# Two-layer graph convolution with residual layer norm: earlier factors in the last phase's steps, another order of work at the beginning, other buffers for destination rows

**Profile.** How to read it: one execution, slowest core, us unless ns; L and a number is a source line. 1 busy time by engine, 2 the same in 40 slices (tenths; PEclk the granted TensorE clock), 3 DMA queues, 4 the chain that set the end, 5 groups by cost and what they waited for, 6 DMA issues and landing times.

```text
span 2979.3 us, 54466 instructions
## 1 busy us (share of the span) xinstructions
PE 2867.0 (96%) x18457; PEld 2583.0 (87%) x18457; DVE 2303.6 (77%) x4050; ACT 1953.8 (66%) x2994; POOL 1778.7 (60%) x1437
## 2 busy tenths in 40 slices
PE   7999999999999999999999999999999989888895
PEld 6999999999999999999888888888888877777774
DVE  6777877777787777777678888888888867777774
ACT  5666666666666666666677777777777745555554
POOL 5666666766666666666556666666666624444444
PEclk8999999999999999999999999999999999999998
DMA  4555555556555555555445555554555556666652
GB/s 152 170 195 175 187 188 172 185 172 199 173 185 185 169 189 172 195 180 179 145 137 167 180 183 182 169 173 169 178 183 183 178 199 223 215 216 216 212 209 106
DMA packets 274123, 539.63 MB, mean 181 GB/s; under 512 B 39979, under 2 KB 167374, under 8 KB 274074
## 3 DMA queue, kind: packets, MB, share of 16 engines
q1 hardware_dynamic: 223898, 439.17, 44.2%
q0 software_dynamic: 50176, 99.91, 9.6%
HBM read 310.16 MB, written 231.91 MB: 182 GB/s over the span
## 4 chain that ended last, share of the span: by engine, by line
PE 75%; DVE 7%; ACT 6%; issue 6%; POOL 4%; DMA 1%; SPq 0%; DVEq 0%; ACTq 0%; POOLq 0%
PE pair L910 34%; PE pair L921 32%; PE pair L901 10%; ACT o L574 3%; DVE stats L631 2%; DVE mean L772 2%; ACT pair L557 2%; DVE xe_lo L778 2%; ACT h_hi L561 2%; POOL xb L373 1%; POOL xe L414 1%; POOL slots L402 1%; DVE mv L638 1%; DMA xn<-h_tab 0%; DVE nb L645 0%
## 5 line engine op out<-in xcount | busy, mean ns | idle before, releaser
L485 ACT ACTIVATE pair<-pair,bias 128x512 f32<-128x512 f32 x784 | 515.6, 664 | 654.2 <-PE pair L910 654.2
L618 DVE TENSOR_TENSOR h_lo<-pair,h_hi 128x1024 fp32r<-128x1024 f32 x392 | 478.7, 1221 | 323.8 <-ACT h_hi L487 322.9
L373 POOL TENSOR_TENSOR xb<-xn,b_row 128x1024 f32<-128x1024 f32 x196 | 469.5, 2396 | 328.6 <-DVE y L625 312.3
L921 PE MATMUL pair<-w_hi,h_hi 128*128 128x256 f32 x1960 | 562.7, 287 | 25.1 <-DVE h_lo L837 16.7
L921 PE MATMUL pair<-w_lo,h_hi 128*128 128x256 f32 x1960 | 557.6, 285 | 0.0
L921 PE MATMUL pair<-w_hi,h_lo 128*128 128x256 f32 x1960 | 557.4, 284 | 0.0
L497 ACT ACTIVATE o<-y,nb,rs 128x256 f32<-128x256 f32 x784 | 407.5, 593 | 93.3 <-DVE nb L645 89.8
L390 POOL DMA_INDIRECT xe<-in_x_dram,idx x392 | 382.8, 976 | 138.7 <-issue 96.7
L625 DVE TENSOR_TENSOR y<-pair,xb 128x1024 f32<-128x1024 f32 x245 | 298.6, 1219 | 199.1 <-ACT o L574 104.7
L467 POOL DMA_INDIRECT out_dram<-o,idx x196 | 235.7, 1202 | 327.2 <-ACT o L574 278.8
L921 PEld LDWEIGHTS pair<-w_hi,h_hi 128*128 128x128 f32 x1960 | 378.6, 193 | 49.1 <-DVE h_lo L837 36.1
(11 more groups left out here) (116 smaller groups left out, 6363.4 us busy)
## 6 DMA issues: line engine op xcount, KB each, us to landing
xn<-in_x_dram SPq DMA_DIRECT2D x196, 512.0 KB, 4.1
out_dram<-o SPq DMA_DIRECT2D x196, 512.0 KB, 4.6
seg<-seg_tab SPq DMA_DIRECT2D x49, 512.0 KB, 6.4
xdb_tab<-xdb SPq DMA_DIRECT2D x49, 512.0 KB
h_tab<-src_h SPq DMA_DIRECT2D x49, 512.0 KB
h_tab<-dst_h SPq DMA_DIRECT2D x49, 512.0 KB, 5.1
run_tab<-run SPq DMA_DIRECT2D x49, 512.0 KB, 5.1
xn<-run_tab SPq DMA_DIRECT2D x49, 512.0 KB, 4.1
```

The costliest lines, as they stand in the source:

```text
L373: nc.gpsimd.tensor_tensor(xb[:, b], xn[:, u], b3_row[:, :].unsqueeze(1).to_broadcast([P, S, D]), ALU.add).then_inc(xb_ok, 1)
L485: nc.scalar.activation(ps[:, k], ps[:, k], ACT.Relu, bias=bias[:, n, k:k + 1]).then_inc(hf_ok[n], 1)
L618: nc.vector.tensor_tensor(h_lo[:, h], ps[:, :, :], h_hi[:, h].bitcast(f32), ALU.subtract).then_inc(hlo_ok[n], 1)
L921: ins = nc.tensor.matmul(ps[:, s // 2, s % 2 * D:(s % 2 + 1) * D], a[:, k, s * P:(s + 1) * P], wx[:, w, k], start=first, stop=end)
```

**Starting point.**

| what | value |
|---|---|
| median of 3 runs | 2983.49 us (2982.53 to 2984.09) |
| the profiled execution | 2981.34 us, span 2979.3 us |
| TensorE busy | 2867.0 us, 96% of the span |
| VectorE, ScalarE, GpSimd busy | 77%, 66%, 60% |
| mean granted TensorE clock | 0.989 of full speed |
| TensorE busy, 100 to 1000 us | 900.0 of 900 us |
| TensorE busy, 2420 to 2940 us | 470.68 of 520 us |

**Computes.**

```python
def _sage_conv(x, src, dst, W_l, b_l, W_r):
    msgs = x[src]
    agg = segment_sum(msgs, dst, num_segments=N_NODES)
    deg = segment_sum(ones(E), dst, num_segments=N_NODES)
    mean = agg / maximum(deg, 1.0)[:, None]
    return mean @ W_l + b_l + x @ W_r
h = relu(_sage_conv(x, src, dst, W1_l, b1, W1_r))
h = relu(_sage_conv(h, src, dst, W2_l, b2, W2_r))
out = layernorm(x + h @ W3 + b3)
```

**Change tried.** In each step of the last phase the factors (reciprocal of the standard deviation, and mean times it) of edges j-3 move on VectorE from the step's end to just ahead of the means. The destination rows of that phase are loaded into dst_h and xdb, which are idle by then, instead of into two slots of xn, and the first loads are issued two to three groups earlier. At the beginning the second tile of x is loaded from ScalarE's queue; the third tile is turned and split ahead of the main loop; the mask is stored and loaded as soon as it is there, apart from the degrees; the low parts of the last two weights and the small biases are made later; and the cleared carry of the second running-sum buffer moves to the turn of the phases.

```diff
+        hd = (dst_h[:, :, :], xdb[:, :, :])
...
-            sp.dma_start(xn[:, 1], rows(x, 1)).then_inc(x_in[1], 16)
...
             def load_hd(j, b):
                 if early(j, 2):
-                    sp.wait_ge(xt_ps, (NG - 1 + j) * K)
-                    sp.wait_ge(xb_ok, NG - 1 + j)
+                    sp.wait_ge(dst_out, 16 * NE)
+                    sp.wait_ge(xdb_out, 16 * NE)
                 after(sp, c_hd_ps, (j - 1) * K)
-                sp.dma_start(xn[:, 2 + b], slots_of(h_tab, j)).then_inc(c_hd_in[b], 16)
+                sp.dma_start(hd[b], slots_of(h_tab, j)).then_inc(c_hd_in[b], 16)
...
+                        if part == "first" and u == 1:
+                            sp.wait_ge(prep, PREP_SAME)
+                            for h in range(2):
+                                sp.dma_start(seg_tab[:, 0, h * 256:(h + 1) * 256], same[h:Q:2, :]).then_inc(seg_out, 16)
+                            sp.wait_ge(seg_out, 32)
+                            sp.dma_start(seg[:, 0], seg_row(0, 0)).then_inc(mask0_in, 16)
...
                     if part == "first" and u == 1:
                         sp.wait_ge(prep, PREP_RDEG)
                         for h in range(2):
-                            sp.dma_start(seg_tab[:, 0, h * 256:(h + 1) * 256], same[h:Q:2, :]).then_inc(seg_out, 16)
                             sp.dma_start(seg_tab[:, 1, h * 256:(h + 1) * 256], rdeg[h:Q:2, :]).then_inc(seg_out, 16)
                         sp.wait_ge(seg_out, 64)
-                        load_seg(0)
+                        sp.dma_start(seg[:, 1], seg_row(0, 1)).then_inc(seg_in, 16)
...
+                    if part == "last" and u == 0:
+                        load_hd(0, 0)
+                        load_hd(1, 1)
+                    if part == "last" and u == 1:
+                        load_run(0, 0)
                     if part == "last" and u == 2:
-                        load_run(0, 0)
                         load_run(1, 1)
-                        load_hd(0, 0)
                     if part == "last" and u == 3:
-                        load_hd(1, 1)
                         load_mask(NE - 1, (NE - 1) % 2)
...
             gather(0, 0, xs_ps, xs_in)
+            own_rows(1)
             gather(0, 1, xd_ps, xd_in)
-            own_rows(1)
...
+            act.dma_start(xn[:, 1], rows(x, 1)).then_inc(x_in[1], 16)
...
+            high_x(2, 0, pair[3])
             nc.scalar.copy(w_hi[:, X3:], w_raw[:, X3:]).then_inc(w_hi_ok, 1)
...
             low_h(1, 0, 1, pair[1])
+            low_x(2, 0, pair[3])
             link(nc.vector.tensor_tensor(same, p_dst, p_prev, ALU.is_equal))
...
-            low_x(2, 0, pair[0])
             dve.wait_ge(w_hi_ok, 3)
-            low_w(X3, 5)
+            low_w(X3, X1L)
...
                 assert done[0] == PREP_RDEG
-                for b in range(2):
-                    if b:
-                        dve.wait_ge(seg_out, 64)
-                    nc.vector.memset(run[:, b, :, G - 1:G], 0.0).then_inc(carry_ok, 1)
+                nc.vector.memset(run[:, 0, :, G - 1:G], 0.0).then_inc(carry_ok, 1)
...
             def sum_up(a, ps):
-                dve.wait_ge(seg_in, 16 * (a + 1))
                 if early(a, 1):
-                    dve.wait_ge(carry_ok, 2)
+                    dve.wait_ge(mask0_in, 16)
+                    dve.wait_ge(carry_ok, 1)
+                else:
+                    dve.wait_ge(seg_in, 16 * (a + 1))
...
             def average(a):
                 dve.wait_ge(run_ok, (a + 1) * K)
+                if early(a, 1):
+                    dve.wait_ge(seg_in, 16)
...
                     if part == "first" and u == 1:
                         degrees()
-                        small_biases()
...
                     if part == "turn" and u == 0:
+                        dve.wait_ge(seg_out, 64)
+                        nc.vector.memset(run[:, 1, :, G - 1:G], 0.0).then_inc(carry_ok, 1)
                         choose(0)
...
+                    if part == "first" and u == 1:
+                        small_biases()
+                        low_w(X1L, 5)
...
                 else:
                     low_second(j - 1, 1 - b)
+                if early(j, 3):
+                    if j:
+                        factors_rows(NG - 3 + j, (NG - 3 + j) % 2)
+                else:
+                    factors_edges(j - 3, 1 - b)
                 if left:
                     means(j + 1, 1 - b)
                     low_hd(j + 1, 1 - b)
...
-                if early(j, 3):
-                    if j:
-                        factors_rows(NG - 3 + j, (NG - 3 + j) % 2)
-                else:
-                    factors_edges(j - 3, 1 - b)
                 if not left:
...
-                    turn(pair[0], xn[:, 2 + b], k).then_inc(c_hd_ps, 1)
+                    turn(pair[0], hd[b], k).then_inc(c_hd_ps, 1)
...
             ins.then_inc(turned_pre, 1)
+            turn_rows(0, 2, pair[3])
...
-                    if not (part == "last" and u >= 2):
+                    if not (part == "last" and u >= 2) and not (part == "first" and u == 0):
                         pe.wait_ge(hlo_ok[0], g + 1)
                         turn_rows(i + (u + 2) // U, (u + 2) % U, pair[u])
...
+                        pe.wait_ge(w_ok, 4)
                         pe.wait_ge(hlo_ok[1], g)
...
-                    if not (part == "last" and u >= 2):
+                    if not (part == "last" and u >= 2) and not (part == "first" and u == 0):
                         pe.wait_ge(xlo_ok, g + 3)
```

More of the change, by code:

```diff
@@ L127, in build @@
             "xb_ok", "y_ok", "stats_ok", "mv_ok", "sd_ok", "rs_ok", "nb_ok", "o_ok"))
-        xs_in, xd_in, seg_in = sem("xs_in"), sem("xd_in"), sem("seg_in")
+        xs_in, xd_in, seg_in, mask0_in = sem("xs_in"), sem("xd_in"), sem("seg_in"), sem("mask0_in")
         xs_ps, xd_ps, src_ps, dst_ps = sem("xs_ps"), sem("xd_ps"), sem("src_ps"), sem("dst_ps")
@@ L757, in sum_up_again @@
                     dve.wait_ge(mean_ok, NE)
+                    dve.wait_ge(carry_ok, 2)
                 elif not early(j, 2):
@@ L1095 @@
 PREP_IDX = 6
+PREP_SAME = 7
 PREP_ENDS = 11
```

**Estimate beforehand.** It took TensorE to become the limit of the last phase once the VectorE-ScalarE loop is shortened. Terms: 52 + 10 + 12 = 74 us, so 2983.5 - 74 = 2909 us; range 2890 to 2934 us.

**After the run.** Run time went down by 3.5%.

The changed kernel takes 2879.51 us (median of 4 runs, 2879.30 to 2879.72) against 2983.01 us before (median of 4 runs), a ratio of 0.9653 (95% interval 0.9637 to 0.9670): 103.5 us, 3.5%, are gone. The profiled span is 2877.5 us against 2979.3, 101.8 us less.

A forecast was written before the change was run, and what follows sets the result against it.

The forecast's parts named there:

- the three places where time would come back: Last phase 52 us, entry to that phase 10 us, beginning about 12 us; 74 us in all.
- a loop between VectorE and ScalarE: Last phase: ScalarE waits for factors, VectorE for o; moving factors ahead of the means shortens it about 2.3 us a step.
- this term: Last phase: with TensorE the limit, its 49.3 us of gaps and a few us of tails come back, 52 us.
- pipeline tails: Last phase: a few us hidden in TensorE's busy time, counted with the 49.3 us of gaps to make 52.
- The entry to the last phase: Destination rows loaded earlier into idle buffers: 10 of TensorE's 12.9 us idle come back.
- a change-over of the pipeline: Entry to the last phase: the pipeline still has to change over, so only 10 of 12.9 us idle come back.
- The beginning: Start of the kernel: TensorE's and VectorE's early waits go, giving about 12 us.
- The two waits that the forecast named: Beginning: second layer waiting for the third tile, VectorE for the stores of mask and degrees; together about 12 us.
- The way to a slower kernel that was named: Last phase: VectorE's order alone limits; factors add about 0.35 us a step, 49 steps lose 17 us; slower 0.02.

**Why the prediction was too small.**

The time fell by 103.5 us, of which 79.9 us come from one thing: the factors (reciprocal of the standard deviation, and mean times it) stand earlier in each step of the last phase. With them alone put back at the end of the step, the changed kernel took 2959.36 us instead of 2879.51, and its 48 steps took 518.8 us, just what they took before the change. The forecast was 74 us in all, 2909 us, with a range of 2890 to 2934: right in direction and in the three places where time would come back, too small by 29.5 us.

That a loop between VectorE and ScalarE held the steps was foretold rightly. Factors at the end of VectorE's step let ScalarE write the normalised rows o late (it stood idle 3.1 us a step for them), and VectorE then waited 2.3 us before it could overwrite y, the rows that o is made from. The forecast said that removing this would make TensorE the limit, and so it came: after the change TensorE is busy in every microsecond of the steps, and VectorE waits about 1.5 us a step for it. That loop, and not the place ahead of the means as such, is what counts: with the factors behind the means, just ahead of xt_lo (the low part of the mean), the time was 2891.91 us, because 1.4 us of VectorE's work then lay behind them and the wait for o shrank to 0.9 us.

Of the loop's two branches the forecast named the shorter one, y waiting for o. The longer was that o stood ahead of relu and h_hi (the high part of the second layer's result) in ScalarE's order: in the chain that ended last before the change a step runs over o, relu and h_hi, and VectorE, done with y, still waited 0.78 us for h_hi. With the factors late but o moved behind h_hi the time was 2914.87 us, 44.5 us less than with the factors late alone; the other 35 us of the 79.9 then hung on y's wait for o.

The step that failed is the size of this term: "I take back the 49.3 us and a few us of pipeline tails that hid in its busy time, 52 in all"; the 49.3 us were TensorE's marked waits in the last phase. The steps gave back 78.4 us. TensorE's idle in them had been 52.9 us, but its busy time also fell, from 465.85 to 440.40 us for the same matmuls at the same clock. So the tails were 25 us and not three, which is most of the 26 us by which the term was too small. A matmul of 512 columns is recorded with 0.39 us (the profile models the ends of matmuls), and in an unbroken stream the next one starts 0.23 us after its start; whoever counts the idle behind a record's end misses the difference at each stop, and the slower restart behind it. From start to start the two stops of a step cost 0.49 + 0.95 + 0.12 us, and only 1.03 us of that was marked as idle. The right sum was to be had from the trace of before: 24 + 24 matmuls and 8 turns take 5.47 + 2.87 + 0.87 = 9.21 us when nothing stops them, a step took 10.81, and 48 x 1.6 = 77 us.

The Trainium skill says in "TensorE: Matmul & The Clock Gate", section "Step-by-step: what each phase is for", that the drain of one matmul overlaps the fill of the next, while a lone matmul cannot hide its drain. The trace agrees as far as it shows starts: 0.39 us recorded for one, 0.23 us from start to start in a stream. In "Perfetto Trace Analysis", section "Identifying the Most-Contended Engine", it says that matmul busy time is no good measure of how close TensorE is to its limit. The trace agrees with that too: the same work shows as 465.85 us busy with stops and as 440.40 us without.

The entry to the last phase was put at 10 us and gave 12 to 13. With the destination rows of the last phase loaded into their old buffer slots (xn) again and at the old points, the changed kernel took 2891.75 us, 12.2 us more; TensorE then stood 9.63 and 1.88 us for those loads. The forecast held back 3 us of 12.9 for a change-over of the pipeline; from 2360 to 2420 us TensorE's idle fell from 12.9 to 2.1 us, and the granted clock in 2390 to 2420 us, 0.81 before, was 0.94.

The beginning was put at 12 us and gave about 10.4, and five kernels with the same beginning differed by up to 4.3 us there. The two waits that the forecast named, TensorE's for the third tile of x and VectorE's for the stores of mask and degrees, are gone: in 20 to 30 us TensorE is busy 9.64 us at full clock, where it was 6.73 at 0.66. But another grew. TensorE stops for 6.6 us up to 41.2 us, until the first running sum is ready, where it had stood 2.4 us, up to 52.7 us, before the change; and the clock is 0.68 in 40 to 50 us:

```profile
41.23 0.55 PE L936 MATMUL pair<-w_hi,h_hi 128*128 128x256 f32 x1 [6.59 <-DVE run L741]
```

VectorE is busy 9.83 of the 10 us from 30 to 40 us, with the moments, small biases and low parts of weights and rows that stand before this sum, so its own order of work, and no longer a load, holds the sum there. That reading is from the trace; no run moved that work away.

The way to a slower kernel that was named, VectorE's order alone limiting the steps so that the factors, ahead of each xt_lo, would cost 0.35 us a step, did not come about: VectorE had 7.7 us of work in a step of 10.81 (less its waits of 2.31 for o and 0.78 for h_hi).

**What to carry to other kernels.**

When the engine that should be the limit stops briefly in each step, price the stop from start to start: take the step's length minus the sum of the engine's unbroken streams, not the idle that the profile marks. When two other engines wait for each other in every step, follow the chain that ended last to see which of the waits is the longer way round, and look for the small instruction that closes the loop, here 0.35 us of factors at the end of a step whose input was ready long before, and move it ahead by as much work as the waits are long. How much work must lie behind it can be worked out from the waits: here 1.4 us of it brought the step from 10.81 to 9.41 us, and the factors' place ahead of the means brought it to TensorE's own 9.18.

**What was unexpected of the hardware.**

Two stops a step, 1.03 us together in the records, cost TensorE 1.63 us a step in time; its recorded busy time fell by 5.5% (465.85 to 440.40 us) when they went, with the granted clock at 1.00 in both.
